# Output of the delta rule and the scans' copies moved in their queues; last feed-forward block with features on partitions

**Profiler page.** How to read it: one execution, slowest core, us unless ns; L and a number is a source line. 1 busy time by engine, 2 the same in 40 slices (tenths; PEclk the granted TensorE clock), 3 DMA queues, 4 the chain that set the end, 5 groups by cost and what they waited for, 6 DMA issues and landing times. The chain is left out here.

```text
span 3084.4 us, 42263 instructions
## 1 busy us (share of the span) xinstructions
PE 2160.1 (70%) x15028; PEld 1456.0 (47%) x15028; DVE 2126.4 (69%) x5404; ACT 1118.5 (36%) x2319; POOL 857.4 (28%) x616
## 2 busy tenths in 40 slices
PE   5577767776675789856657468888885776566656
PEld 3455555554453667622125247447774552111144
DVE  4999999999744556558864857754443255999931
ACT  2344333344333244343321246423332344333234
POOL 2223222222130300024410022064320141798800
PEclk9788888888777789976778679989996898798878
DMA  4111111111100054300000023000002000000000
GB/s 167 56 57 65 61 57 58 55 66 55 48 20 30 3 199 168 124 37 0 0 1 9 0 99 105 24 1 1 1 1 70 28 1 28 1 0 0 0 1 14
DMA packets 41657, 131.97 MB, mean 43 GB/s; under 512 B 4336, under 2 KB 10608, under 8 KB 35568
## 3 DMA queue, kind: packets, MB, share of 16 engines
q1 hardware_dynamic: 41456, 129.36, 11.3%
HBM read 82.16 MB, written 47.19 MB: 42 GB/s over the span
## 5 line engine op out<-in xcount | busy, mean ns | idle before, releaser
L2847 POOL TENSOR_TENSOR sub_drive<-sub_delta_u,xn_tok 128x512 f32<-128x512 f32 x192 | 360.3, 1905 | 129.9 <-ACT xn_tok L2828 99.7
L2816 PE MATMUL banks<-sub_state_out,ident 128*128 128x512 f32 x384 | 276.3, 815 | 153.9 <-DVE sub_state_out L2867 152.7
L2857 DVE TENSOR_TENSOR_SCAN sub_state<-sub_decay,sub_drive 128x512 f32<-128x512 f32 x192 | 328.5, 1713 | 44.5 <-ACT sub_decay L2836 35.0
L984 DVE MATCH_REPLACE8 sub_topk_work<-sub_topk_best,sub_topk_work 128x256 f32<-128x256 f32 x896 | 356.6, 410 | 0.0
L977 DVE MAX8 sub_topk_best<-sub_topk_work 128x8 f32<-128x256 f32 x896 | 312.9, 412 | 0.0
L1030 POOL TENSOR_TENSOR sub_probs<-sub_probs,sub_topk_work 128x1024 f32<-128x1024 f32 x32 | 75.5, 2360 | 583.1 <-ACT sub_topk_work L605 583.1
L2816 PEld LDWEIGHTS banks<-sub_state_out,ident 128*128 128x128 f32 x384 | 76.5, 240 | 323.2 <-DVE sub_state_out L2867 321.4
L482 PE MATMUL banks<-fold,sub_own_out 128*128 128x64 f32 x64 | 21.8, 443 | 210.4 <-DVE sub_own_out L655 210.4
L863 PE MATMUL banks<-ctx_feat,weights 128*128 128x256 f32 x512 | 149.4, 445 | 10.8 <-ACT weights L904 10.8
L2836 ACT ACTIVATE sub_decay<-sub_delta,sub_neg_a 128x504 f32 x192 | 128.8, 711 | 59.1 <-DVE sub_state L2857 59.1
L870 PE MATMUL banks<-weights,ctx_feat 128*128 128x512 f32 x256 | 131.9, 642 | 11.3 <-ACT weights L904 11.3
(11 more groups left out here) (561 smaller groups left out, 5299.1 us busy)
## 6 DMA issues: line engine op xcount, KB each, us to landing
kv<-weights SPq DMA_DIRECT2D x144, 256.0 KB, 2.0
sub_kv_pairs<-kv SPq DMA_DIRECT2D x32, 1024.0 KB, 6.3
kv<-weights SPq DMA_DIRECT2D x16, 512.0 KB, 2.6
sub_kv_pairs<-kv SPq DMA_DIRECT2D x16, 512.0 KB, 3.5
ctx_feat<-in_ctxT SPq DMA_DIRECT2D x1, 4096.0 KB, 15.4
sub_kv_pairs<-kv SPq DMA_DIRECT2D x16, 256.0 KB, 3.8
sub_ctx_rows<-in_ctx SPq DMA_DIRECT2D x1, 4096.0 KB, 15.6
weights<-in_w SPq DMA_DIRECT2D x1, 3771.0 KB, 20.4
```

Source lines behind the costliest of these rows:

```text
L984: step(nc.vector.match_replace(work[:, g % 2, i, :], best[:, i, :], src[:, i, :], NEG))
L2816: nc.tensor.matmul(k.banks[:, c, :], k.ident[:, :], part[:, i % NP, :], start=(n == 0), stop=(n == STATES - 1)).then_inc(k.sem("parts_used ...
L2847: nc.gpsimd.tensor_tensor(drive[:, i % ND, :], du[:, c, cols], brow[:, n % (AHEAD + 1), :], ALU.mult).then_inc(k.sem("drive_ready"), 1)
L2857: nc.vector.tensor_tensor_scan(state[:, i % NS, :], decay[:, i % NB, :], drive[:, i % ND, :], 0.0, ALU.mult, ALU.add).then_inc(k.sem("scan ...
```

**Starting point.**

| what | value |
|---|---|
| time, median of 3 runs | 3095.65 us (3093.58 to 3100.72) |
| profiled execution, its time / its span | 3086.22 us / 3084.4 us |
| busy share of the span | PE 70%, DVE 69%, ACT 36%, POOL 28% |
| mean granted TensorE clock | 0.835 |
| part of the first scan half of sublayer 4, 1366 to 1466 us | PE 61.6 us busy, DVE 80.8, ACT 31.0, POOL 45.0 of 100 |
| most of the delta rule's tiles, 2150 to 2350 us | PE 165.3 us busy, DVE 86.0, ACT 70.4, POOL 55.1 of 200; clock 0.91 |
| tiles of the last sublayer, 2969 to 3079 us | PE 79.0 us busy, DVE 17.1, ACT 54.8 of 110; clock 0.87 |

**Computes.**

```python
def _L3_attn_ref(x, W_in, conv_w, conv_b, W_x, W_dt, b_dt, A_log, D, W_out):   # sublayer 10; 4 holds a like scan of 256 channels
    ...
    dA = jnp.exp(delta[..., None] * A)
    dBx = delta[..., None] * Bp[:, :, None, :] * xv[..., None]
    _, h = jax.lax.associative_scan(comb, (dA, dBx), axis=1)     # h_t = dA_t h_(t-1) + dBx_t, 16 states
    y = jnp.einsum('bldn,bln->bld', h, Cp)
    y = y + xv * D
    return y @ W_out

# sublayer 7, the end of the delta rule
    wts = jax.nn.softmax(logits, -1)
    o = wts[..., 0:1] * ms_out + wts[..., 1:2] * delta_out + wts[..., 2:3] * v_direct
    o = o * jax.lax.rsqrt(jnp.mean(o * o, -1, keepdims=True) + 1e-05) * o_norm_w
    return o.reshape(b, L, h * dv) @ Wo

def _L3_ffn_ref(x, w_up, w_down):                                 # sublayer 11
    def _ternary_linear(x, w):
        alpha = jnp.mean(jnp.abs(w))
        w_t = jnp.sign(w) * (jnp.abs(w) > 0.5 * alpha).astype(w.dtype)
        w_q = w + jax.lax.stop_gradient(w_t - w)
        rms = jnp.sqrt(jnp.sum(x * x, axis=-1, keepdims=True)) / jnp.sqrt(jnp.asarray(d, x.dtype))
        x_norm = x / (rms + 1e-08)
        return jnp.einsum('bsd,fd->bsf', x_norm, w_q)
    h = jax.nn.gelu(_ternary_linear(x, w_up), approximate=False)
    return _ternary_linear(h, w_down)
...
x = x + _L3_attn_ref(_layernorm(x), ...)
x = x + _L3_ffn_ref(_layernorm(x), L3_ffn_w_up, L3_ffn_w_down)
```

**Patch.** The order of ScalarE's `copy_b` in the scan moves from the first to the last chunk of a state. In the delta rule's mix generator some steps move by `yield`s. `token_product` uses four banks in turn. The ternary weights of sublayer 11 are made in place during sublayer 10's last product. Sublayer 11's normalization folds the first row norm into its rate; the hidden layer is made with features on partitions, the row sums of squares come from TensorE's product with ones and is applied when the output is added; each tile is stored by itself.

```diff
--- before.py
+++ after.py
@@ -128,7 +128,7 @@
         nc.vector.reciprocal(k.q_inv[:, :], k.q_inv[:, :])
 
 
-def normalize(k, src=None, turn=True, scale=None, shift=None, fresh=False, twice=False, keep=None, loads=None, weights=None, extra=None):
+def normalize(k, src=None, turn=True, scale=None, shift=None, fresh=False, twice=False, unit=False, keep=None, loads=None, weights=None, extra=None):
 
 
     src = k.x if src is None else src
@@ -161,9 +161,14 @@
                 if twice:
                     rate = k.rate
                     link(nc.vector.tensor_tensor(rate[:, tiles], k.meanvar[:, tiles, 1], k.rstd[:, tiles], ALU.mult))
-                    link(nc.vector.tensor_tensor(rate[:, tiles], rate[:, tiles], k.rstd[:, tiles], ALU.mult))
-                    nc.vector.tensor_scalar(rate[:, tiles], rate[:, tiles], LN_EPS, None, ALU.add).then_inc(k.sem("var_again"), 1)
+                    again = nc.vector.tensor_tensor(rate[:, tiles], rate[:, tiles], k.rstd[:, tiles], ALU.mult)
+                    if not unit:
+                        link(again)
+                        again = nc.vector.tensor_scalar(rate[:, tiles], rate[:, tiles], LN_EPS, None, ALU.add)
+                    again.then_inc(k.sem("var_again"), 1)
                     dve.wait_ge(k.sem("std_again"), n + 1)
+                    if unit:
+                        link(nc.vector.tensor_scalar(rate[:, tiles], rate[:, tiles], 1e-8, None, ALU.add))
                     link(nc.vector.reciprocal(rate[:, tiles], rate[:, tiles]))
                     link(nc.vector.tensor_tensor(rate[:, tiles], rate[:, tiles], k.rstd[:, tiles], ALU.mult))
                 for t in range(tiles.start, tiles.stop):
@@ -2312,77 +2317,78 @@
 
 def layer11_ffn(k, w):
 
+
     nc = k.nc
     nh = HIDDEN // P
+    halves = TOKENS // BANK
+    units = [(h, c) for h in range(halves) for c in range(nh)]
     with ExitStack() as ctx:
...
+        hidT = k.sb(ctx, "hidden_feat", [P, nh, TOKENS])
+        square = k.sb(ctx, "square", [P, 2, BANK])
+        total = k.sb(ctx, "square_total", [P, TOKENS])
+        rate = k.sb(ctx, "hidden_rate", [P, TILES])
+        norms = k.banks[:, 0, 0:TILES]
         with nc.Block() as block:
-
 
             @block.tensor
             def _(pe):
...
+                for n, (h, c) in enumerate(units):
+                    if n >= 4:
+                        pe.wait_ge(k.sem("gelu_ready"), n - 3)
+                    for i in range(CHUNKS):
+                        last = nc.tensor.matmul(k.banks[:, n % 4, :], w["w1"][:, i, c * P:(c + 1) * P], k.xnT[:, i, h * BANK:(h + 1) * BANK],
+                                                start=(i == 0), stop=(i == CHUNKS - 1))
+                    last.then_inc(k.sem("hidden_ready"), 1)
+                for t in range(TILES):
+                    pe.wait_ge(k.sem("gelu_ready"), nh * (t // 4 + 1))
+                    if t >= 4:
+                        pe.wait_ge(k.sem("added"), t - 3)
+                    for c in range(nh):
+                        last = nc.tensor.matmul(k.banks[:, 4 + t % 4, 0:D], hidT[:, c, t * P:(t + 1) * P], w["w2"][:, c, :],
+                                                start=(c == 0), stop=(c == nh - 1))
+                    last.then_inc(k.sem("branch_ready"), 1)
+                    if t == 0:
+                        pe.wait_ge(k.sem("total_ready"), halves * nh)
+                        for j in range(TILES):
+                            last = nc.tensor.matmul(norms[:, j:j + 1], total[:, j * P:(j + 1) * P], w["ones"][:, 0:1], start=True, stop=True)
+                        last.then_inc(k.sem("norms_ready"), 1)
+
+            @block.scalar
+            def _(act):
+                for n, (h, c) in enumerate(units):
+                    act.wait_ge(k.sem("hidden_ready"), n + 1)
+                    nc.scalar.activation(hidT[:, c, h * BANK:(h + 1) * BANK], k.banks[:, n % 4, :], ACT.Gelu).then_inc(k.sem("gelu_ready"), 1)
+                act.wait_ge(k.sem("norms_ready"), 1)
+                nc.scalar.activation(rate[:, :], norms, ACT.Sqrt, scale=1.0 / HIDDEN).then_inc(k.sem("rms_ready"), 1)
 
             @block.vector
             def _(dve):
-
                 link = linker(dve, k.sem("dve_step"))
...
+                for n, (h, c) in enumerate(units):
+                    cols = slice(h * BANK, (h + 1) * BANK)
+                    dve.wait_ge(k.sem("gelu_ready"), n + 1)
+                    if c == 0:
+                        nc.vector.tensor_tensor(total[:, cols], hidT[:, c, cols], hidT[:, c, cols], ALU.mult).then_inc(k.sem("total_ready"), 1)
+                        continue
+                    if n >= 2:
+                        dve.wait_ge(k.sem("total_ready"), n - 1)
+                    link(nc.vector.tensor_tensor(square[:, n % 2, :], hidT[:, c, cols], hidT[:, c, cols], ALU.mult))
+                    dve.wait_ge(k.sem("total_ready"), n)
+                    nc.vector.tensor_tensor(total[:, cols], total[:, cols], square[:, n % 2, :], ALU.add).then_inc(k.sem("total_ready"), 1)
+                dve.wait_ge(k.sem("rms_ready"), 1)
+                link(nc.vector.tensor_scalar(rate[:, :], rate[:, :], 1e-8, None, ALU.add))
+                link(nc.vector.reciprocal(rate[:, :], rate[:, :]))
+                for t in range(TILES):
+                    dve.wait_ge(k.sem("branch_ready"), t + 1)
+                    nc.vector.scalar_tensor_tensor(k.x[:, t, :], k.banks[:, 4 + t % 4, 0:D], rate[:, t:t + 1], k.x[:, t, :],
+                                                   ALU.mult, ALU.add).then_inc(k.sem("added"), 1)
+
+            @block.sync
+            def _(sp):
+                for t in range(TILES):
+                    sp.wait_ge(k.sem("added"), t + 1)
+                    k.store_tile(sp, t)
         k.clear()
-
...
-        two_layers(k, F32, TILES, x_act, x_dve, h_act, lambda *_: None, h_dve, finish, w1, w2,
-                   (xq, xqT, hq, hqT, k.ident[:, :], k.banks[:, 5, :], k.banks[:, 0:2, :].rearrange("p b n -> p (b n)")))
 
 
 PROTOS, RANK = 32, 16
@@ -2603,7 +2609,7 @@
 DECAYS = 4
 
 
-def token_product(k, src, w, chunks, evacuate):
+def token_product(k, src, w, chunks, evacuate, beside=None):
 
     nc = k.nc
     with nc.Block() as block:
@@ -2611,20 +2617,67 @@
         @block.tensor
         def _(pe):
             for t in range(TILES):
-                if t >= 2:
-                    pe.wait_ge(k.sem("tile_used"), t - 1)
+                if t >= 4:
+                    pe.wait_ge(k.sem("tile_used"), t - 3)
                 for c in range(chunks):
-                    last = nc.tensor.matmul(k.banks[:, t % 2, 0:D], src[:, c, t * P:(t + 1) * P], w[:, c, :],
+                    last = nc.tensor.matmul(k.banks[:, t % 4, 0:D], src[:, c, t * P:(t + 1) * P], w[:, c, :],
                                             start=(c == 0), stop=(c == chunks - 1))
                 last.then_inc(k.sem("tile_ready"), 1)
+                if beside and t == 3:
+                    beside.pe(pe)
+
+        if beside:
+            @block.scalar
+            def _(act):
+                beside.act(act)
 
         @block.vector
         def _(dve):
             link = linker(dve, k.sem("dve_step"))
             for t in range(TILES):
                 dve.wait_ge(k.sem("tile_ready"), t + 1)
-                evacuate(dve, link, t, k.banks[:, t % 2, 0:D])
+                evacuate(dve, link, t, k.banks[:, t % 4, 0:D])
+                if beside:
+                    beside.dve(dve, link, t)
     k.clear()
+
+
+class TernaryWeights:
+
+
+    def __init__(self, k, ctx, w, loaded):
+        self.k, self.w, self.loaded = k, w, loaded
+        self.flat = [w["w1"].rearrange("p a b -> p (a b)"), w["w2"].rearrange("p a b -> p (a b)")]
+        self.work = k.xn[:, :, :].rearrange("p t d -> p (t d)")
+        self.tot = k.sb(ctx, "abs_total", [P, 2])
+        self.th = k.sb(ctx, "thresholds", [P, 4])
+
+    def act(self, act):
+        k = self.k
+        act.wait_ge(*self.loaded)
+        for i in range(2):
+            if i:
+                act.wait_ge(k.sem("abs_ready"), i)
+            k.nc.scalar.activation(self.work, self.flat[i], ACT.Abs, accum_out=self.tot[:, i:i + 1]).then_inc(k.sem("abs_ready"), 1)
+
+    def pe(self, pe):
+        k = self.k
+        pe.wait_ge(k.sem("abs_ready"), 2)
+        k.nc.tensor.matmul(k.banks[:, 7, 0:2], self.w["ones"], self.tot[:, :], start=True, stop=True).then_inc(k.sem("total_ready"), 1)
+
+    def dve(self, dve, link, t):
+        k, nc, th = self.k, self.k.nc, self.th
+        if t == 3:
+            dve.wait_ge(k.sem("total_ready"), 1)
+            nc.vector.tensor_scalar(th[:, 0:2], k.banks[:, 7, 0:2], 0.5 / (HIDDEN * D), None, ALU.mult)
+            link(nc.vector.tensor_scalar(th[:, 2:4], k.banks[:, 7, 0:2], -0.5 / (HIDDEN * D), None, ALU.mult))
+        if t < 3 or t > 6:
+            return
+        i = (t - 3) // 2
+        if t % 2:
+            link(nc.vector.tensor_scalar(self.work, self.flat[i], th[:, 2 + i:3 + i], None, ALU.is_lt))
```

(50 more changed lines are left out.)

**Predicted.** The prediction took all three places to be bound by the order of queues rather than by an engine. It summed 55 + 30 + 18 = 103 us saved, so 2993 us, between 2970 and 3022.

**After the run.** The edit saved 3.6% of the run time.

| | before | after |
|---|---|---|
| time, median | 3098.18 us (3093.58 to 3104.67, 4 runs) | 2984.72 us (2981.01 to 2994.50, 4 runs) |
| ratio | | 0.9637, 95% interval 0.9607 to 0.9667 |
| profiled execution, time / span | 3086.22 / 3084.4 us | 2986.31 / 2984.5 us |
| mean granted TensorE clock | 0.835 | 0.847 |

The kernel is 113.5 us faster; 103 us were forecast.

The account below looks back on a forecast made before the run.

Parts of the forecast that it names:

- the last sublayer: Sublayer 11: 121.6 us from weights' reduction to last addition becomes 64, with 2 saved and 5 lost elsewhere; saves about 55 us.
- the scans: Sublayer 4: without the B row copy holding up the decay, 1.1 us saved for each of 28 states, 30 us.
- the delta rule: TensorE's 28.2 us of waits in eight tiles for the normalized mix go, part comes back; saves 18 us.
- 64 us from the first product to the last addition: Last sublayer after the change: 59 us of products, 2 us for norm columns, 3 us at the low clock.
- the products: Last sublayer's two products follow each other with nothing to wait for, counted as 59 us.
- the 3 us at the low clock: Last sublayer: 3 us lost to the low TensorE clock after the idle normalization.
- The norm columns: Last sublayer: 2 us added to the products for the norm columns.
- The longer normalization: Last sublayer's normalization grows by 1.5 us, counted against the saving.
- the ternary passes: Moved beside sublayer 10's last product, they lengthen that product by 3.5 us.
- The final store: End of the kernel: 2 us less for the final store.
- The rival to slower: Last sublayer held at low clock (59 becomes 118 us), delta tiles 6 us longer, scans gain nothing: about 3150 us; chance 0.01.

**Why the prediction was right.**

The forecast was 2993 us, made up of 55 us from the last sublayer, 30 from the scans and 18 from the delta rule. The measured time is 2984.72 us, inside the range of 2970 to 3022, and all three parts gained. Changed alone, they gained 63, 39 and 9 us: two were forecast too small and one twice too large, so part of the closeness of the sum (103 us forecast, 113.5 measured) is luck.

**The main cause is the last sublayer: changed alone it takes 63 us off (3030.15 against 3093.84 us), of about 111.** Before, each tile went through square, root, scaling, transposes and copies between its two products, and TensorE, which sets the end there, was busy 79.0 of 107.1 us at a mean granted clock of 0.87, with 12.9 us in transposes. After, it is busy 57.1 of 57.2 us at 1.00. The two products themselves went from 68.9 to 55.7 us, so in them the lower clock had cost at most 13 us. With the tiles put back as they were (and one store at the end) and only the ternary weights left ahead, the kernel took 3038.14 us, 54 us more than with the whole change, and the trace gives 4.4 us of that to the single store; so the chain from tile to tile is worth about 50 us and, by the stretches of the traces (134.5 against 122.1 us, less 4 us in sublayer 10), the weights made ahead about 8.

- *The forecast counted 64 us from the first product to the last addition.* It took 57.6 us (2924.62 to 2982.26). Two terms were too large: the products, counted as 59 us from the rows of one tile, took 55.7 us, and the 3 us at the low clock did not come: the granted clock averaged 0.54 while the normalization's 16 transposes ran (2919 to 2923 us), and was at its high level, 1.00, in the 1.6 us between their end and the first product and from there on. The norm columns took 1.84 us (2 counted).
- *The longer normalization was to cost 1.5 us and the ternary passes beside sublayer 10's product 3.5 us.* Measured: 1.2 us and 3.8 us, the whole of sublayer 10 being 4.0 us longer.
- *The final store was to save 2 us.* From the last addition's end to the end of the span took 6.7 us before and takes 2.2 us now, 4.5 us less; seven of the eight stores are now issued before the last addition.

**Scans: right in place, too small in size.** In sublayer 4 ScalarE's copy of the next state's B row, which waits for TensorE, stood ahead of a decay that was ready; the change puts it behind. The forecast took 1.1 us off each of 28 states for that, 30 us, by the pace of sublayer 10 (2.15 us for a chunk of 512 columns). With this copy moved alone the kernel was 39 us faster, and in its trace sublayer 4 is 37.8 us shorter. The mis-sized term is the saving for each state, 1.1 us against 37.8/28 = 1.35; the mechanism has two parts, of which the prediction named only the first (it took the faster pace over from sublayer 10 without giving its cause). VectorE's waits for a decay that stood behind the copy fell from 24.7 us to nothing. And its scans, without any change to them, became 10.5 us shorter in sum, for GpSimd, which makes the scans' second operand (the drive), no longer pauses before each. That this pace is a matter of when GpSimd starts, and not of the work, was shown by making GpSimd's drive in the changed kernel wait for the scan two chunks back instead of three: no engine had more to do, VectorE's scans waited 10.7 us in sublayer 4 (9.5 without this edit), and a chunk took 2.45 us instead of 2.15, 20.1 us more in sublayer 4 and 39.2 us in sublayer 10. With the copy moved but the late starts kept, sublayer 4's stretch is thus 263.3 - 245.9 = 17.4 us shorter than in the kernel before; the rest of the 37.5 us hangs on the pace.

**Delta rule: the right wait, but not all of it could be filled.** TensorE waited 28.2 us for the normalized mix before it could transpose it, and the change moves that transpose behind other tiles' work in its queue. The forecast took these 28.2 us and gave back about 10, leaving 18. With these steps moved alone the kernel was 9.0 us faster (4.6 to 13.3), the stretch 9.2 us shorter in its trace. The step that failed is that the 28.2 us were taken as those of eight like tiles: 11.9 us of them are the two waits at the end, of 5.9 us each, when the last tiles have no other tile's work behind them, and no order of the queue fills those. Of the 16.3 us that could be filled, 2.8 us came back in the wait for the copy of the transposed mix (0.9 to 3.7 us), which the forecast had named, and 4.0 us in the wait for ScalarE's copies in the solve (1.4 to 5.4 us), which it had not. A steady tile went from 33.81 to 31.16 us. What is left between these waits and the 9 us is small changes of other idle and busy times, not traced one by one.

**The rival to slower.** It had TensorE held at the low clock once it ran without pauses in the last sublayer, each delta tile 6 us longer and no gain in the scans. The opposite came: the clock was 1.00 through the whole stretch, and it was the version with gaps that had 0.87. The Trainium skill ("TensorE: Matmul & The Clock Gate", "What's actually happening") says that activity releases the throttle and idling brings it back; the trace agrees, with 1.00 where TensorE is busy 57.1 of 57.2 us and 0.87 where it idles 28 of 107 us.

The two profiled executions differ by 99.9 us and the medians by 113.5; that of the kernel before, at 3086.22 us, was faster than its four timed runs (3093.58 us and more). Code that is the same in all kernels is part of the noise: sublayer 6 takes 151.4 to 162.5 us in seven traces, in no order that follows the changes, and sublayer 4 with the old place of the copy takes 263.3 us in one trace and 266.3 us in two others. So a stretch of a single trace is sure only to a few us, and so are the shares that are read from one.

**What to carry to other kernels.**

Where a row norm only scales a linear product, apply it after the product: it leaves the chain, and a layout with features on partitions makes the first product's output the second one's operand without a transpose. When a wait is counted as removable, look at it instance by instance; the last stages of a software pipeline keep theirs. In an in-order queue put a copy that waits for a slow releaser behind the work that is already ready, and expect a gain that is larger than the wait where the gap also set the phase of two engines.

**What the runs showed of the hardware.**

VectorE's scan with two operands in SBUF and GpSimd's product of two SBUF operands do not run beside each other at their own speeds. Alone, the scan takes 1.21 us (the last one of a half, when GpSimd's last drive is done), and the drive 1.28 us (the first one of a half, before any scan runs). In the changed kernel, timelines of 2884 to 2886 us and 1377 to 1378.5 us:

```profile
2882.16 2.19 POOL L2900 TENSOR_TENSOR sub_drive<-sub_delta_u,xn_tok 128x512 f32<-128x512 f32 x1
```

```profile
2885.93 1.21 DVE L2910 TENSOR_TENSOR_SCAN sub_state<-sub_decay,sub_drive 128x512 f32<-128x512 f32 x1
```

```profile
1377.68 1.28 POOL L2900 TENSOR_TENSOR sub_drive<-sub_delta_u,xn_tok 128x512 f32<-128x512 f32 x1 [10.69 <-ACT xn_tok L2881]
```

The drive takes these 1.28 us also when it starts at a scan's end. With both in steady work one or both take longer: scans of 1.64 us with drives of 2.15 us when GpSimd's next drive is always queued already, scans of 1.9 to 2.0 us with drives of 1.28 us when the drive is released by the scan's semaphore. The first way gives 2.15 us a chunk, the second 2.45 us. The Trainium skill ("SBUF — State Buffer", "SBUF: two separate sides") says that a VectorE operation with two SBUF inputs and a GpSimd operation that reads SBUF take one port pair in turn, for a whole instruction each, and that the loser waits. The slow way nearly agrees: scan and drive alone are 1.21 + 1.28 = 2.49 us, near its 2.45 us, and a scan started 0.4 us after the drive is 0.7 to 0.8 us longer than alone, where 0.9 us of the drive are left. The fast way does not: its 2.15 us lie 0.34 us below that sum, so the two must overlap in part, and the measurement decides against whole turns; which part overlaps, no run here shows. Of a drive's 2.15 us of busy time beside such scans, 0.87 us are therefore more than it takes alone, and a faster drive in the rows (1.28 us) went with the slower kernel.
